# Rotating queries and keys with VectorE's shuffle instead of a second projection, with maxima reduced two banks at a time

## The edit

The second projection with swapped weights is gone. The plain projection of a quarter is written into a PSUM bank of its own (`R`). VectorE multiplies it by the sines into SBUF, by the cosines in place, shuffles the first product between neighbouring partitions, and later subtracts it from the second (the sign of the sine table turns with the swap). The three instructions up to the shuffle (`sines`), the subtraction (`rotated`) and the low part (`low`) are now separate pieces in VectorE's order, with reductions between them. The maxima have the other two banks, and from the second half of the first pair on one reduction takes both (128x2x512 to 128x2). Two quarters of a pair are rotated one step earlier than before, so the first step rotates six quarters, the following ones four, and the seventh two. Three smaller edits go with it: the matmuls that subtract the maxima from the first score of a half come after the second score, the row of maxima goes out in one DMA instead of two, and GpSimd splits the weights at the start of a step.

```diff
+NEXT, AFTER = 4, 8
+ROTATED = (2, 0, 1, 3)
+def maxima_items(what, first, slots):
+    return [[(slot, what, n)] for n, slot in enumerate(slots, first)]
+def dve_item(what, n=0):
+    return [(None, what, n)]
+def product(slot, n):
+    return [(slot, "rope", n), (None, "sines", n)]
 SUM = [(6, "sum", 0)]
-ROPE = [(slot, "rope", n) for n, slot in enumerate((2, 6, 10, 14))]
-LOW, INVERT, NORMALISE = ([(None, what, n) for n in range(count)]
-                          for what, count in (("low", 4), ("invert", 1), ("normalise", 1)))
-ROWS1, ROWS2 = [(30, "rows1", 0)], [(10, "rows2", 1)]
-STEP = MAX2[:1] + ROPE[:1] + LOW[:1] + MAX2[1:3] + ROPE[1:2] + SUM + LOW[1:2] + MAX2[3:] + INVERT + \
-       ROPE[2:3] + ROWS2 + LOW[2:3] + MAX1[:1] + ROPE[3:] + LOW[3:] + MAX1[1:3] + NORMALISE + MAX1[3:9] + ROWS1 + MAX1[9:]
-
-OWN = [(slot, "max2", n) for n, slot in enumerate((0, 1, 3, 4, 5, 7, 8, 9), MAXIMA // 2)]
-FIRST = OWN[:2] + ROPE[:1] + LOW[:1] + OWN[2:5] + ROPE[1:2] + LOW[1:2] + OWN[5:] + ROPE[2:3] + ROWS2 + LOW[2:3] + \
-        MAX1[:1] + ROPE[3:] + LOW[3:] + MAX1[1:3] + [(18, "v", V_LATE)] + MAX1[3:5] + [(22, "v", V_LATE + 1)] + \
-        MAX1[5:9] + ROWS1 + MAX1[9:]
-
-
-OWN_LAST = [(slot, "max2", n) for n, slot in enumerate((0, 1, 3, 4, 5, 7), EARLY)]
-LAST = OWN_LAST[:5] + SUM + OWN_LAST[5:] + \
+ROWS1, ROWS2 = [(29, "rows1", 0)], [(13, "rows2", 1)]
+A, B = maxima_items("max2", EARLY, (1, 3, 5, 7, 9, 11)), maxima_items("max1", 0, (13, 15, 17, 19, 21, 23, 25, 27, 29, 31))
+STEP = dve_item("rotated", NEXT + 0) + A[0] + dve_item("low", NEXT + 0) + A[1] + A[2] + product(5, NEXT + 1) + SUM + \
+    A[3] + dve_item("rotated", NEXT + 1) + A[4] + dve_item("low", NEXT + 1) + dve_item("invert") + A[5] + \
+    B[0] + ROWS2 + product(13, NEXT + 3) + B[1] + dve_item("rotated", NEXT + 3) + B[2] + dve_item("low", NEXT + 3) + \
+    B[3] + B[4] + product(21, AFTER + 2) + B[5] + dve_item("rotated", AFTER + 2) + B[6] + dve_item("low", AFTER + 2) + \
+    dve_item("normalise") + B[7] + B[8] + ROWS1 + product(29, AFTER + 0) + B[9]
...
+HIGH_FIRST = {7: NEXT + 2, 11: NEXT + 0, 15: NEXT + 1, 19: NEXT + 3, 23: AFTER + 2}
+HIGH_STEP = {2: NEXT + 0, 10: NEXT + 1, 18: NEXT + 3, 26: AFTER + 2}
...
+def turns_until(pair, n):
+    return 4 * (pair - 1) + ROTATED.index(n) + 1
...
+        MM = ctx.enter_context(nc.psum_tensor("M", [P, 2, HALF], f32))
+        RB = ctx.enter_context(nc.psum_tensor("R", [P, HALF], f32))
+        MB = [MM[:, 0, :], MM[:, 1, :], RB[:, :]]
...
-                at = M_AT[unit]
-                if at >= M_RING:
-                    pe.wait_ge(m_used, at - M_RING + 1)
-                    before = M_UNITS[at - M_RING]
-                    if before[0] == "proj" and before[1]:
-
-                        pe.wait_ge(lo_done, 4 * (before[1] - 1) + before[2] + 1)
-                return MB[at % M_RING]
+                if unit == BEHIND_TURNS:
+                    pe.wait_ge(lo_done, turns_until(NP - 1, ROTATED[-1]))
+                elif M_BEFORE[unit]:
+                    pe.wait_ge(m_used, M_AT[M_BEFORE[unit]] + 1)
+                return MB[M_BANK[unit]]
...
-                if n == 0:
+                if n == ROTATED[0]:
                     pe.wait_ge(pair_split, 2 * (p + 1))
-                    pe.wait_ge(near_done, 4 * p)
-                for what, weights in (("swap", (near_h, near_l)), ("proj", (wp_h[p % 2], wp_l[p % 2]))):
-                    pair_product(m_bank(what, p, n), in_order(*weights), n).then_inc(m_ready, 1)
+                if turns_until(p, n) > 1:
+                    pe.wait_ge(lo_done, turns_until(p, n) - 1)
+                else:
+                    pe.wait_ge(m_used, M_AT[BEFORE_TURNS] + 1)
+                pair_product(RB, in_order(wp_h[p % 2], wp_l[p % 2]), n).then_inc(proj_ready, 1)
...
-                    if k == 0:
-
-                        pe.wait_ge(rows_in, 32 * (2 * p + half + 1))
+                    if k == 1:
+                        less_maxima(i - 1)
+                    if k:
+                        less_maxima(i)
+
+                def less_maxima(i):
+
+                    half = i // NT
+                    q = slice(half * HALF, (half + 1) * HALF)
+                    if i % NT == 0:
+                        pe.wait_ge(rows_in, 16 * (2 * p + half + 1))
                     for h in range(2):
-                        pe.matmul(banks[h][:, :], spread[head(h), :], mrows[head(h), q], start=False, stop=True)\
-                            .then_inc(t_ready, 1)
+                        pe.matmul(TB[T_AT["score", p, 2 * i + h] % T_RING][:, :], spread[head(h), :], mrows[head(h), q],
+                                  start=False, stop=True).then_inc(t_ready, 1)
...
-            def neighbours(p):
-
-                act.wait_ge(pair_split, 2 * (p + 1))
-                if p > 1:
-                    act.wait_ge(m_ready, M_AT["swap", p - 1, 3] + 1)
-                for dst, src in ((near_h, wp_h[p % 2]), (near_l, wp_l[p % 2])):
-                    dst, src = (w[:, :, :].rearrange("r k (n a) -> r k n a", a=2) for w in (dst, src))
-                    for a in range(2):
-                        act.activation(dst[:, :, :, a], src[:, :, :, 1 - a].bitcast(f32), ACT.Copy).then_inc(near_done, 1)
...
-                for h in range(2):
-                    act.dma_start(mrows[DH * h:DH * h + 1, half * HALF:(half + 1) * HALF].bitcast(f32),
-                                  top[TPH * h:TPH * (h + 1), half, :].bitcast(f32)).then_inc(rows_in, 16)
+                act.dma_start(mrows[0:P:DH, half * HALF:(half + 1) * HALF].bitcast(f32), top[:, half, :].bitcast(f32))\
+                    .then_inc(rows_in, 16)
...
-                    if p + 2 < NP and i == SPLIT_AT:
+                    if p + 2 < NP and i == (0 if p else SPLIT_AT):
...
-            def rotate(p, n):
+            def sines(p, n):
 
                 kind, cols = n // 2, slice(n % 2 * HALF, (n % 2 + 1) * HALF)
-                if n == 0:
-                    if p == 1:
-                        dve.wait_ge(late_rope, 1)
-                bank = filled("swap", p, n)
-                dve.tensor_tensor(swapped[:, kind, cols], bank[:, :], cos_sin[:, 1, cols], ALU.mult).then_inc(m_used, 1)
-                bank = filled("proj", p, n)
-                dve.tensor_tensor(bank[:, :], bank[:, :], cos_sin[:, 0, cols], ALU.mult).then_inc(turned, 1)
-                dve.wait_ge(turned, 4 * (p - 1) + n + 1)
-                dve.tensor_tensor(bank[:, :], bank[:, :], swapped[:, kind, cols], ALU.add).then_inc(m_used, 1)
+                if p == 1 and n == ROTATED[0]:
+                    dve.wait_ge(late_rope, 1)
+                dve.wait_ge(proj_ready, turns_until(p, n))
+                part, stages = swapped[:, kind, cols], 3 * (turns_until(p, n) - 1)
+                dve.tensor_tensor(part, RB[:, :], cos_sin[:, 1, cols], ALU.mult).then_inc(stage_done, 1)
+                dve.tensor_tensor(RB[:, :], RB[:, :], cos_sin[:, 0, cols], ALU.mult).then_inc(stage_done, 1)
+                dve.wait_ge(stage_done, stages + 1)
+                dve.stream_shuffle(part, part, NEIGHBOURS).then_inc(stage_done, 1)
+
+            def rotated(p, n):
+
+                kind, cols = n // 2, slice(n % 2 * HALF, (n % 2 + 1) * HALF)
+                dve.wait_ge(stage_done, 3 * turns_until(p, n))
+                dve.tensor_tensor(RB[:, :], RB[:, :], swapped[:, kind, cols], ALU.subtract).then_inc(turned, 1)
 
             def low(p, n):
 
                 kind, cols = n // 2, slice(n % 2 * HALF, (n % 2 + 1) * HALF)
-                dve.wait_ge(hi_done, 4 * (p - 1) + n + 1)
+                dve.wait_ge(hi_done, turns_until(p, n))
                 high, dst = ((k_high, k_low), (q_high, q_low))[kind]
-                bank = MB[M_AT["proj", p, n] % M_RING]
-                dve.tensor_tensor(dst[p % 2][:, cols], bank[:, :], high[p % 2][:, cols].bitcast(f32), ALU.subtract)\
+                dve.tensor_tensor(dst[p % 2][:, cols], RB[:, :], high[p % 2][:, cols].bitcast(f32), ALU.subtract)\
                     .then_inc(lo_done, 1)
 
             def maxima(p, n):
                 part, m = n // NT, n % NT
-                for h in range(2):
-                    at = h * TPH + m // 2
-                    dve.tensor_reduce(mxp[:, part, at, m % 2:m % 2 + 1], filled("max", p, n, h)[:, :], AX.X, ALU.max)\
-                        .then_inc(m_used, 1)
+                at = m // 2
+                if p or part:
+                    dve.wait_ge(m_ready, M_AT["max", p, n, 1] + 1)
+                    dve.tensor_reduce(mxp[:, part, at:NT:TPH, m % 2], MM[:, :, :], AX.X, ALU.max).then_inc(m_used, 2)
+                else:
+                    for h in range(2):
+                        dve.tensor_reduce(mxp[:, part, h * TPH + at, m % 2:m % 2 + 1], filled("max", p, n, h)[:, :],
+                                          AX.X, ALU.max).then_inc(m_used, 1)
```

(94 more changed lines are left out.)

## What the kernel has to compute

```python
h = layernorm(x) * (1 + ca) + sa                # modulated per batch, then a second layernorm inside
q = (h @ w_down_q.T) @ w_up_q.T                 # 16 heads of 64
k = (h @ w_down_kv.T) @ w_up_k.T
e, o = x[..., 0::2], x[..., 1::2]               # for q and for k
rot = stack([e * cos - o * sin, e * sin + o * cos], -1)
attn = softmax(q_rot @ k_rot.T / 8)             # 1024 x 1024 for each head
x = x + ga * (attn @ v @ w_out.T + h)
...                                             # layernorm, feed-forward, residual
```

## The kernel as it stood

| | |
|---|---|
| time, median of 3 runs | 511.37 us (510.18 to 511.5) |
| the profiled execution | 513.87 us; span of its slowest core 512.1 us |
| granted TensorE clock, by core | 0.948 to 0.989 |
| TensorE busy (matmul) | 495.7 us, 97% of the span |
| VectorE, ScalarE, GpSimd busy | 332.3, 237.8, 337.6 us |
| reductions for the maxima (VectorE) | 256 of 683 ns, 162.2 us |
| additions of exponentials on GpSimd | 192 of 1291 ns and 32 of 1495 ns |
| chain of work that ended last | TensorE 79%, VectorE 6%, DMA 5%, ScalarE 3%, GpSimd 2% |

### Profiler output for the unedited kernel

How to read it: one execution, slowest core, us unless ns; L and a number is a source line. 1 busy time by engine, 2 the same in 40 slices (tenths; PEclk the granted TensorE clock), 3 DMA queues, 4 the chain that set the end, 5 groups by cost and what they waited for, 6 DMA issues and landing times.

```text
span 512.1 us, 7883 instructions; the slowest of 8 cores (500.7 to 512.1 us)
## 1 busy us (share of the span) xinstructions
PE 495.7 (97%) x2848; PEld 308.1 (60%) x2848; DVE 332.3 (65%) x597; ACT 237.8 (46%) x473; POOL 337.6 (66%) x273
## 2 busy tenths in 40 slices
PE   5999889999999999999999999999999999999997
PEld 5866455545544555555455555555544757899997
DVE  4788677568767776875777678587661129474432
ACT  1355534544554464454445545544545152743640
POOL 3269157796898798789788879977999655211100
PEclk8699989999999999999999999999999899788887
DMA  8500200001601200110120100011003000000001
GB/s 238 159 0 0 105 0 2 1 2 43 216 2 41 54 1 14 31 51 2 43 52 2 43 25 19 2 43 44 0 7 121 0 2 0 2 0 22 1 22 41
DMA packets 12550, 18.59 MB, mean 36 GB/s; under 512 B 5728, under 2 KB 9312, under 8 KB 12000
## 3 DMA queue, kind: packets, MB, share of 16 engines
q1 hardware_dynamic: 11568, 16.45, 10.5%
q10 hardware_dynamic: 944, 1.64, 1.0%
HBM read 12.66 MB, written 1.11 MB: 27 GB/s over the span
## 4 chain that ended last, share of the span: by engine, by line
PE 79%; DVE 6%; DMA 5%; ACT 3%; issue 3%; POOL 2%; ACTq 1%; POOLq 0%
PE O L710 19%; PE T L675 13%; PE M L441 10%; PE M L485 6%; PE M L533 5%; PE T L559 5%; PE T L680 5%; PE M L559 5%; DVE mxp L1144 4%; DMA mrows<-top 3%; DMA VS<-in_w_mod 2%; PE T L468 2%; ACT Pt L874 2%; POOL acc L1022 2%; PE T L500 1%
## 5 line engine op out<-in xcount | busy, mean ns | idle before, releaser
L1022 POOL TENSOR_TENSOR acc<-acc,Pt 128x512 f32<-128x512 f32 x192 | 243.8, 1291 | 50.1 <-ACT Pt L874 40.4
L1144 DVE TENSOR_REDUCE mxp<-M 128x1 f32<-128x512 f32 x256 | 162.2, 683 | 69.7 <-PE M L485 69.4
L874 ACT ACTIVATE Pt<-T 128x512 f32<-128x512 f32 x256 | 134.7, 600 | 107.2 <-PE T L680 106.2
L710 PE MATMUL O<-Pt,Vp 128*64 128x512 f32 x512 | 123.9, 605 | 0.0
L710 PEld LDWEIGHTS O<-Pt,Vp 128*64 128x64 f32 x512 | 31.1, 136 | 58.5 <-issue 46.2
L485 PE MATMUL M<-k_high,q_high 64*128 64x512 f32 x256 | 60.9, 443 | 1.5 <-DVE k_low L1137 1.4
L1022 POOL TENSOR_TENSOR acc<-Pt 128x512 f32<-128x512 f32 x32 | 47.1, 1495 | 17.3 <-ACT Pt L874 17.3
L485 PEld LDWEIGHTS M<-k_high,q_high 64*128 64x128 f32 x256 | 29.0, 184 | 45.5 <-DVE mxp L1144 20.3
L680 PE MATMUL T<-mrows,spread 64*128 64x512 f32 x256 | 53.0, 399 | 2.1 <-DMA mrows<-top 1.8
L675 PE MATMUL T<-q_high,k_high 64*128 64x512 f32 x256 | 54.6, 411 | 0.0
L675 PE MATMUL T<-q_high,k_low 64*128 64x512 f32 x256 | 52.3, 394 | 0.0
(11 more groups left out here) (172 smaller groups left out, 739.2 us busy)
## 6 DMA issues: line engine op xcount, KB each, us to landing
Vp<-VS SPq DMA_DIRECT2D x8, 512.0 KB, 2.9
rb<-inverse_sums SPq DMA_DIRECT2D x14, 256.0 KB, 4.0
w_sb<-in_w SPq DMA_DIRECT2D x2, 1024.0 KB, 7.1
xt<-in_x SPq DMA_DIRECT2D x2, 512.0 KB, 6.0
VS<-in_w_mod ACTq DMA_DIRECT2D x1, 1024.0 KB, 12.7
wp<-in_w_pair SPq DMA_DIRECT2D x8, 128.0 KB, 4.2
cos_sin<-in_rope SPq DMA_DIRECT2D x1, 1024.0 KB, 13.2
wo<-in_w_out SPq DMA_DIRECT2D x1, 1024.0 KB, 5.0
```

Source lines behind the costliest of these rows:

```text
L710: mm = pe.matmul(OB[DH * h:DH * h + DH, :], Vp[u][:, k, DH * h:DH * h + DH], Pt[:, (2 * i + h) % P_RING, :], start=(k == 0), stop=(k == NT ...
L874: act.activation(Pt[:, j % P_RING, :], bank[:, :], ACT.Exp, scale=SCALE).then_inc(t_used, 1)
L1022: added = pool.tensor_tensor(sl, Pt[:, (j - 2 + h) % P_RING, :] if k == 1 else sl, Pt[:, (j + h) % P_RING, :], ALU.add)
L1144: dve.tensor_reduce(mxp[:, part, at, m % 2:m % 2 + 1], filled("max", p, n, h)[:, :], AX.X, ALU.max)\
```

## Measured

Faster: a run takes 3.7% less time than it did.

The changed kernel takes 491.77 us (median of 4 runs, 490.81 to 495.13) against 511.06 us before: a ratio of 0.963, 95% interval 0.959 to 0.968, or 19.3 us less.

A forecast was written before the change was run, and what follows sets the result against it. TensorE was taken to bound the steady steps. Removed matmuls, 28 x 0.83 = 23 us, of which 19 us were counted as visible, bring 511.06 us to a forecast of 492 us, between 485 and 502.

The forecast's parts named there:

- The direction: Whole kernel: faster with chance 0.90, within 0.3% with 0.03, slower with 0.07.
- main cause: Steady steps: TensorE sets the pace, busy 44.16 of 44.4 us; removing the swapped projection's matmuls takes 23 us off the path.
- The term for one quarter: Projection on TensorE: each rotated quarter loses three swapped matmuls, 0.83 us; 28 quarters make 23 us.
- What else a step gained: Each step: subtracting the maxima later, behind the scores, may save a few tenths of a microsecond.
- GpSimd was said to hold TensorE up at times: Steady step: GpSimd's additions take 37.1 us plus weight splitting, within two microseconds of TensorE, so it sometimes delays TensorE.
- The first step gained little, as said: First step: with six quarters instead of four, VectorE comes to some 42 of 48 us, so little is gained.
- The way to a slower kernel: Two maxima banks: TensorE waits 0.35 us at 16 units, 5.6 us a step against 3.3 saved; about 526 us; slower 0.07.
- the forecast of 19 us: Whole kernel: 19 of the 23 us of removed TensorE work counted as showing in the time.

## Review

### Why the prediction was right, and where its terms were off

The forecast was 492 us and the kernel took 491.8 us. The direction and the main cause were right; the closeness owes something to errors that cancel.

- **Main cause: TensorE does less work in a loop that it bounds.** The swapped projection was three matmuls for each of 28 quarters. With as many matmuls put back, all else as changed, the kernel took 512.6 us, 20.8 us more than the changed kernel's 491.8. The steady step went from 44.1 to 40.3 us by the change and back to 43.0 with the matmuls.
- **The term for one quarter was right.** The prediction took 0.83 us for each of 28 quarters, the distance from the first swapped matmul to the first plain one, 23 us together. A quarter went from 1.72 us on TensorE (219.19 to 220.91) to 0.89. Over a whole steady step, each matmul counted from its start to the next start, the projections went from 6.73 to 3.52 us: 0.80 for each quarter, 22.5 us in 28. The matmuls put back cost less, 2.7 us in a step of four quarters, 0.68 each: there the second product follows the first into the same bank and its first matmul lasts 0.23 us to the next start, where the plain product behind the swapped one paid 0.33 (220.02 to 220.35). So that run prices the matmuls taken away somewhat too low.
- **What else a step gained was put too low.** The prediction allowed a few tenths of a microsecond a step for the later subtraction and expected a steady step of 41.1 us, 3.3 less than a window of 44.4 us that was 0.3 us longer than the step. The step was 40.3 us, 3.8 less than the 44.1 that it really took. By the timelines of core 2 of either kernel, start to start, 3.2 us of this are the projections. The rest is 0.34 us at the transposes of the maxima (0.40 to 0.06), 0.15 at the scores and their subtractions (15.45 to 15.30) and 0.10 at the coarse products (5.52 to 5.42). Reducing two banks in one instruction is not the cause: one bank at a time gave the same 40.3 us step. The projection in a bank of its own, in place of a ring that it shared with the maxima, and the new order of the pieces weren't taken back alone, so which of them made these small savings stays open.
- **GpSimd was said to hold TensorE up at times; in the steady step looked at it did not.** In an undisturbed steady step of 40.5 us GpSimd is busy 37.2 us and TensorE 39.89, and no addition stands in the chain of waits. The prediction set the splitting of the weights on top of 37.1 us of additions; GpSimd's 37.49 us of a step before held both already, 3.6 us under the step that was forecast and not two.
- **The first step gained little, as said, but VectorE is only a part of the reason.** From the first use of its row of maxima to that of the next step it went from 47.8 to 46.7 us on core 2 of either kernel. VectorE is busy 38.6 us in it, where at most some 42 were forecast, and TensorE waits for VectorE's reductions six times, 2.8 us together, against 1.6 us for VectorE before. The other part is that the step now rotates six quarters and so loses six matmuls and not twelve. These come back in the seventh step, which rotates two and went from 44.1 to 39.5 us.
- **The way to a slower kernel did not come about.** It had TensorE wait 0.35 us for VectorE at each of 16 pairs of maxima in every step. In a steady step TensorE waits for a reduction once, 0.35 to 0.6 us ahead of the last pair.
- **A loss that the prediction did not name: the row of maxima in step 1.** The change sends the row for the second half of a step three places later, and the time until TensorE needs it shrank from 8.4 us (sent at 129.81, used at 138.20 on core 4 before) to 3.5 us. In step 1 it now leaves between the two halves of a 2 MB load of weights and takes 7.3 us; TensorE waits 3.84 us, then runs 4.7 us at a granted clock of 0.64, a mean over both levels (core 4), and the step is 45.3 to 46.6 us instead of some 40.4 on six of eight cores. With the load sent later, step 1 was 40.2 to 40.7 us on all eight cores and the kernel took 488.7 us. On the two cores that escaped, the second half of the load came 0.80 us behind the row instead of 0.33 (core 2), or all of it behind the row (core 6). Why they differ is not shown.

From the first use of a row in the first step to that in the last, core 2 went from 312.1 to 288.1 us, 24.0 us less, and core 4, which lost time in step 1, from 312.1 to 294.7, 17.4 less. The last step got 2.3 us longer on both (41.7 to 44.0 us from its first to its last subtraction), with 3.4 us of it at the lower clock level. So the forecast of 19 us had the matmuls about right and the other savings too small, and left out a loss of five to six microseconds on six cores and a longer last step; that these made up for each other is luck. How much of the measured 19.3 us lies outside the loop is open: in the profile of the kernel before, its two slowest cores, 6 and 7, took 135.1 and 137.9 us from the start of the last step to the end, the other six 126.3 to 127.9.

The Trainium skill, in "DMA: Bandwidth & Descriptors", section "Issuing engines are not separate DMA queues", says that transfers started by different engines run on the same 16 DMA engines and interleave. The trace agrees: the row was issued by ScalarE and the load by SyncE, and the row's 4 KB took 7.31 us at a DMA share of 1.00 where it took 3.65 us with the load out of the way (core 0 of that run).

### What to carry to other kernels

Where one engine fills its step and the others have idle time, moving work from it to another engine pays by what the moved instructions hold the first engine for, start to start. Put them back alone to see that, and compare the starts: in another place the same matmuls can cost less than those taken away (0.68 against 0.80 us here). Making an instruction cheaper on an engine that has idle time, such as pairing the reductions here, paid nothing. After a reordering, list every small transfer that the bound engine waits for, and compare the time it now has with how long it is under way beside the largest load that can start at the same moment.

### What was not expected of the hardware

- A short wait of TensorE cost more than its length: the 3.84 us were followed by 4.7 us at a mean granted clock of 0.64. In the kernel that subtracts at once the same row was waited for 4.51 us on core 4, and the 3.3 us of full work that followed were granted 0.50, the lower of the two levels (1.2 of 2.4 GHz), as its windows show:

```profile
141.70:145.00 3.30, 3.25 (x14) 2.12 (x16) 0.19 (x1) 1.80 (x4) 0.04 (x1) 0.50 0.62 251
```

- The row of maxima took 1.6 us ahead of the first half of a step in the kernel before (from the second of its two DMAs of 2 KB). Ahead of the second half in the changed kernel its one DMA of 4 KB took 3.6 to 4.0 us beside the spread of the softmax sums, and 6.6 to 7.9 us beside the load of weights on the six cores that it held up. Over the eight cores of the changed kernel and of the three others with the load at this place, 23 rows had the load's second half 0.27 to 0.33 us behind them and were used 5.2 to 8.3 us after they left; 9 rows had it 0.76 us or more behind them and were used after 2.7 to 3.9 us. That the second half decides is read from these times; no run moved it alone.
- VectorE's shuffle of 128x512 values in place took 0.736 us, near a product of the same size out of PSUM (0.68 us). The Trainium skill, in "VectorE: DVE Perf Modes", section "The perf-mode tier table (the rule you actually need)", gives about 2400 ns for 2048 elements; a quarter of that, an estimate from the page, would be 600 ns, and the trace's 736 ns decides.
